# Who adds the third and fourth rotated pair: VectorE or GpSimd

## The chip, the core and the metric

The kernel runs on one core of a Trainium2 chip. The metric is the device time in microseconds (us) of one execution; smaller is better. A core has five instruction queues that run beside each other and meet only at semaphores: TensorE (PE in the profile), VectorE (DVE), ScalarE (ACT), GpSimd (POOL) and SyncE (SP), which only issues DMAs here. Each engine works through its own instructions in program order. An instruction that waits for a semaphore holds everything behind it on that engine.

## The reference

One block of a transformer on 4 sequences of 256 tokens with 256 features, in 32 bit:

```
h = layernorm(x) * (1 + ca) + sa
q = rope(h @ wq)     # 16 heads of 128
k = rope(h @ wk)     #  4 heads, each shared by 4 query heads (a group)
v = h @ wv
scores = q k^T / sqrt(128), causal, window of 129 keys
x = x + ga * (softmax(scores) @ v) @ wo
h = layernorm(x) * (1 + cb) + sb
x = x + gb * (mixture_of_64_experts(h, top 6) + shared_expert(h))
```

The rotation `rope` turns pairs of features: `y0 = x0 cos - x1 sin`, `y1 = x0 sin + x1 cos`. The weights are laid out so that the two members of a pair lie in the upper and the lower 64 partitions. A head is then rotated as `head * cos + swapped_head * sin`, where `swapped_head` has the two halves of the partitions exchanged and `sin` carries the sign.

## The kernel before

**Stages.** A batch element is one step (`row_step(b, tail)`, b = 0 to 3, about 70 us each). Each of the five engines has a `row_step` of its own, and the order of the calls in it is written out by hand. Steps 1 to 3 also carry the tail of the element before (the second layer norm, router and shared expert). After the four steps the 64 experts run in 16 groups of 4, from about 307 us to the end.

**Rotation.** In a step 10 pairs of heads are rotated, numbered r: r = 0 and 1 hold the four key heads, r = 2 and 3 the query heads of group 0, r = 4 and 5 those of group 1, and so on. A pair goes through five instructions:

- TensorE projects it into one of two banks (`project`, L1302).
- VectorE multiplies the bank by the cosines into `heads_of(r)` in SBUF (`cosines`, L820).
- ScalarE copies the bank with its halves exchanged into `swapped(r)` (`swap`, L550 and L551). This frees the bank, for which the projection after the next waits.
- GpSimd multiplies `swapped(r)` by the sines (`sines`, L462).
- The sum of the two products is made by VectorE for r < 4 (`rotate`, L826), and by GpSimd for r >= 4, in `sines` right behind its own product (L466).

The semaphores `rope_first` (VectorE's sums) and `rope_rest` (GpSimd's) count the sums; `roped(b, r)` gives the semaphore and the count that stand for a pair. It is asked by the scores of group g (L1319: pair 2g + 3, so group 0 waits for pair 3), by `swap` before it overwrites a buffer, and by SyncE once in the last step (pair 9).

**The order around the change.** TensorE's step begins: pairs 0 and 1, the first half of the output projection left from the step before (L1374), pairs 2 and 3, its second half, the two value projections (L1312), pair 4, score 0 (mask by L1323, products by L1326), pair 5, scores 1 and 2 (L1329, L1332), pair 6, the transposes of the tail's rows (`rows_t`, L1411), pair 7. The value projections lie in the same two banks as the pairs: pair 4 needs the first of them to be freed, which VectorE does in `values(b, 0)` (L849) by subtracting ScalarE's rounded copy (L562); pair 5 needs `values(b, 1)`.

VectorE's step begins: cosines 0, 1, 2, rotate 0, cosines 3, rotate 1, then `residual` (L879, reads a PSUM bank), rotate 2, values 0, `residual_add` (L885), rotate 3, values 1, then the statistics of the layer norm (L735 to L743), cosines 4, maxima 0 (L833, of score 0), the normalised rows (L746), cosines 5, `rows_modulate` (L899, L903: two sums and products in SBUF), maxima 1 and 2. `rows_t` on TensorE waits for L903. In step 0 there is no tail: a split of weights (L814) stands in the place of `residual`, and `residual_add` is absent.

GpSimd's step begins: for steps 1 to 3 two instructions on the next input, sines 0, 1, 2, 3, then a power for the layer norm (L494), sines 4, 5, 6, and products of probabilities (L474).

Of the kernel before, what the change touches and what calls it, by code (L numbers as in the profile page):

```python
# [88 lines left out]
def bass_adaln_attention_moe(nc, x, c_t, wmod, wq, wk, wv, wo, gate_t, w_gate, w_up, w_down_a, w_down_b,  # L89
                             sw_gate, sw_up, sw_down, rope, masks, small, iota_row, out):  # L90
    ctx = ExitStack()
    with ctx:
# [3 lines left out]
        def sem(name):  # L96
            return ctx.enter_context(nc.semaphore(name))
# [49 lines left out]
        def swapped(r):  # L147

            return (swap_a if r % 4 < 2 else swap_b)[:, r % 2]
# [111 lines left out]
        cos_done, swap_done, sin_done, rope_first, rope_rest = (  # L261
            sem("cos_done"), sem("swap_done"), sem("sin_done"), sem("rope_first"), sem("rope_rest"))
# [47 lines left out]
        def heads_of(r):  # L310

            return k_s[:, 2 * r:2 * r + 2] if r < 2 else q_s[:, (r // 2 - 1) % 2, 2 * (r % 2):2 * (r % 2) + 2]
# [4 lines left out]

        def roped(b, r):

            return (rope_first, 4 * b + r + 1) if r < 4 else (rope_rest, 6 * b + r - 3)  # L320

        def gathered(g):

# [109 lines left out]
        def _(pool):  # L433
# [24 lines left out]
            def sines(b, r):  # L458

                pool.wait_ge(swap_done, 10 * b + r + 1)  # L460
                sin = rope_s[:, 3 if r < 2 else 1, :]
                nc.gpsimd.tensor_tensor(swapped(r), swapped(r),  # L462
                                        sin.unsqueeze(1).to_broadcast([P, 2, SEQ]), ALU.mult).then_inc(sin_done, 1)
                if r >= 4:
                    pool.wait_ge(sin_done, 10 * b + r + 1)
                    nc.gpsimd.tensor_tensor(heads_of(r), heads_of(r), swapped(r), ALU.add)\  # L466
                      .then_inc(rope_rest, 1)

# [253 lines left out]
        def _(dve):  # L722
# [27 lines left out]
            def first_stats(b):  # L750
                dve.wait_ge(in_x0 if b == 0 else in_x, 16)
                norm_stats(pre, b * BT, var1, first_mv[:, b * BT:(b + 1) * BT], first_var[:, b * BT:(b + 1) * BT])

            def first_apply(b):
                dve.wait_ge(rstd1, b + 1)
                for t in range(BT):
                    last = norm_apply(xn_s[:, t, :], b * BT, t, first_mv[:, b * BT:(b + 1) * BT],
                                      first_rstd[:, b * BT:(b + 1) * BT])
                last.then_inc(xn_ready, 1)
# [51 lines left out]
            def split_low(k):  # L811

                dve.wait_ge(w_hi_ready, k + 1)
                V.tensor_tensor(chunk(k)[:, 1], loaded(k), chunk(k)[:, 0].bitcast(F32), ALU.subtract)\  # L814
                 .then_inc(w_lo_dve, 1)

            def cosines(b, r):
                dve.wait_ge(pj_full, PJ_USES * b + PJ_ROPE[r] + 1)
                cos = rope_s[:, 2 if r < 2 else 0, :].unsqueeze(1).to_broadcast([P, 2, SEQ])
                V.tensor_tensor(heads_of(r), pj[PJ_ROPE[r] % 2][:].rearrange("p (h s) -> p h s", h=2), cos,  # L820
                                ALU.mult).then_inc(cos_done, 1)

            def rotate(b, r):
                dve.wait_ge(sin_done, 10 * b + r + 1)
                dve.wait_ge(cos_done, 10 * b + r + 1)
                V.tensor_tensor(heads_of(r), heads_of(r), swapped(r), ALU.add).then_inc(rope_first, 1)  # L826

            def maxima(b, s):
                g, i = divmod(s, 3)
                dve.wait_ge(sc_full, 12 * b + s + 1)  # L830
                heads = GROUP if i == 0 else 2
                lo = 0 if i == 0 else GROUP + 2 * (i - 1)
                V.tensor_reduce(nmax[:, g % 2, lo:lo + heads],  # L833
                                work[WORK_SCORE[s] % 4][:].rearrange("p (h k) -> p h k", h=heads),
                                AX_X, ALU.max, negate=True).then_inc(max_done, 1)
# [11 lines left out]
            def values(b, t):  # L847
                dve.wait_ge(v_hi, 2 * b + t + 1)
                V.tensor_tensor(v_s[:, 1, t, :], pj[PJ_V[t] % 2][:], v_s[:, 0, t, :].bitcast(F32), ALU.subtract)\  # L849
                 .then_inc(v_out, 1)  # L850

            def take_probs(b, g):
                for i in range(3):
                    dve.wait_ge(trans_hi, 12 * b + 3 * g + i + 1)
                    V.tensor_tensor(prob_t[:, i, 1], work[WORK_TRANS[3 * g + i] % 4][:],  # L855
                                    prob_t[:, i, 0].bitcast(F32), ALU.subtract).then_inc(trans_out, 1)
# [157 lines left out]
            def row_step(b, tail):  # L1014

                cosines(b, 0)
                cosines(b, 1)
                if not tail:
                    split_low(CH_V)
                cosines(b, 2)  # L1020
                rotate(b, 0)
                cosines(b, 3)
                rotate(b, 1)
                if tail:
                    tail.residual()
                else:
                    split_low(CH_Q[1])
                rotate(b, 2)
                values(b, 0)
                if tail:  # L1030
                    tail.residual_add()
                rotate(b, 3)
                values(b, 1)
                if tail:
                    tail.stats()
                else:
                    first_stats(1)
                cosines(b, 4)
                maxima(b, 0)
                if tail:  # L1040
                    if not tail.shared:
                        tail.keep_gate()
                    tail.rows()
                else:
                    split_low(4)
                cosines(b, 5)
                if tail:
                    tail.rows_modulate()
                else:
                    first_apply(1)  # L1050
                maxima(b, 1)
                maxima(b, 2)
                if tail:
                    tail.take_h()
                cosines(b, 6)
                if not tail:
                    take_modulation(0)
                inverses(b, 0)
                cosines(b, 7)
                if tail:  # L1060
                    tail.top6()
                maxima(b, 3)
                if tail and tail.shared:
                    tail.shared_hidden(0)
                if not tail:
                    first_take(1)
                maxima(b, 4)
                if tail:
                    tail.scores()
                else:  # L1070
                    split_low(5)
                maxima(b, 5)
                if tail and tail.shared:
                    tail.shared_hidden(1)
                cosines(b, 8)
                inverses(b, 1)
                cosines(b, 9)
                take_probs(b, 0)
                if tail:
                    tail.take_key()  # L1080
                else:
                    first_stats(2)
                maxima(b, 6)
                maxima(b, 7)
                if not tail:
                    split_low(6)
                take_mix(b, 0)
                if tail and tail.shared:
                    tail.shared_hidden(2)
                maxima(b, 8)  # L1090
                if tail:
                    tail.first_round(0)
                else:
                    take_modulation(1)
                    split_low(7)
                take_probs(b, 1)
                maxima(b, 9)
                inverses(b, 2)
                maxima(b, 10)
                maxima(b, 11)  # L1100
                take_mix(b, 1)
                if tail:
                    tail.first_round(1)
                else:
                    first_stats(3)
                take_probs(b, 2)
                inverses(b, 3)
                if not tail:
                    first_apply(2)
                    split_low(8)  # L1110
                take_mix(b, 2)
                if tail:
                    tail.first_round(2)
                else:
                    first_take(2)
                    first_apply(3)
                    split_low(9)
                take_probs(b, 3)
                if tail:
                    tail.first_round(3)  # L1120
                    if tail.shared:
                        tail.shared_out()
                take_mix(b, 3)
                if not tail:
                    first_take(3)
# [592 lines left out]
```

## Time and profile before

| | us |
|---|---|
| median of 3 runs (lowest to highest) | 397.88 (397.17 to 397.89) |
| the profiled execution | 397.88 |
| its span | 396.1 |
| TensorE busy | 363.6 |
| VectorE busy | 278.4 |
| ScalarE busy | 195.2 |
| GpSimd busy | 161.1 |

The span runs from the first to the last instruction that the profile shows; 1.78 us of the profiled execution lie around it. Busy times of different engines overlap and don't add up. A row of the timeline gives the start and the duration of an instruction (or of several alike, xN), and in brackets the idle time of the engine before it and whose event ended that. On VectorE the next instruction is often shown to start up to 0.1 us before the one ahead of it ends.

### The profile page before, as it was taken

The page shows a single profiled execution, that of the slowest core. Times are in us where ns is not written, and L with a number is a line of the kernel's source. Part 1 is how long each engine was busy: PE and PEld are TensorE (multiplying, and loading weights), DVE is VectorE, ACT ScalarE, POOL GpSimd, SP SyncE. Part 2 cuts the span into 40 slices and gives each one's busy share as a digit, 9 for nine tenths or more (in the row PEclk, how much of TensorE's full clock was granted, in tenths as well). Part 3 has the DMA queues.
Part 4 walks back from the last instruction along what each step waited for, and adds up shares of the span by engine and source line. Part 5 has one row for each costly group of instructions (what it writes and reads, how often), then busy time and mean ns, then how long its engine had stood idle before and what let it go on. Part 6 is the DMA issues. An engine that isn't in the chain of part 4 may idle for free.

```text
span 396.1 us, 7663 instructions
## 1 busy us (share of the span) xinstructions
PE 363.6 (92%) x2645; PEld 294.8 (74%) x2647; DVE 278.4 (70%) x581; ACT 195.2 (49%) x562; POOL 161.1 (41%) x138
## 2 busy tenths in 40 slices
PE   8879899899899999989999999899998799999994
PEld 4667677698787899878789988788876356666663
DVE  3899788969986675898667599767678554343344
ACT  2755966343757733375773347766311233333330
POOL 3548763523847242375724237843200732220002
PEclk9999999999999999999999999899999999999998
DMA  8990001000000001000000100197778499999943
GB/s 266 385 334 3 2 0 56 0 2 0 4 33 2 0 2 54 0 0 33 0 0 0 55 0 2 46 378 266 271 270 309 127 395 371 359 361 351 362 132 108
DMA packets 20771, 52.85 MB, mean 133 GB/s; under 512 B 2852, under 2 KB 9732, under 8 KB 20744
## 3 DMA queue, kind: packets, MB, share of 16 engines
q1 hardware_dynamic: 19288, 49.22, 35.4%
q0 software_dynamic: 768, 2.62, 2.0%
q10 hardware_dynamic: 688, 0.66, 0.5%
q8 instruction: 16, 0.26, 0.3%
q14 instruction: 11, 0.09, 0.1%
HBM read 50.11 MB, written 2.38 MB: 133 GB/s over the span
## 4 chain that ended last, share of the span: by engine, by line
PE 43%; DVE 25%; issue 17%; POOL 8%; ACT 5%; DMA 1%; DVEq 1%; POOLq 0%; ACTq 0%
PE bank L1571 7%; PE bank L1374 6%; PE bank L1612 5%; PE bank L1359 4%; PE bank L1302 4%; DVE nmax L833 3%; ACT area L574 3%; PE bank L1332 3%; POOL rotation L462 2%; POOL area L474 2%; PE bank L1626 2%; DVE area L820 2%; PE bank L1622 2%; PE bank L1348 2%; DVE area L826 2%
## 5 line engine op out<-in xcount | busy, mean ns | idle before, releaser
L574 ACT ACTIVATE area<-bank,nmax 128x128 f32<-128x128 f32 (+1 forms) x128 | 52.3, 422 | 33.2 <-DVE nmax L833 33.0
L1302 PE MATMUL bank<-h_cur,weights 128*128 128x256 f32 x456 | 63.8, 293 | 4.9 <-DVE mixing L849 3.7
L1302 PEld LDWEIGHTS bank<-h_cur,weights 128*128 128x128 f32 x456 | 58.1, 194 | 10.2 <-DVE mixing L849 5.4
L474 POOL TENSOR_TENSOR area<-area,rinv 128x512 f32<-128x512 f32 x32 | 37.1, 1180 | 45.2 <-DVE rinv L839 45.2
L462 POOL TENSOR_TENSOR rotation<-rotation 128x512 f32<-128x512 f32 x24 | 33.3, 1393 | 52.8 <-ACT rotation L551 52.6
L1374 PE MATMUL bank<-weights,split_s 128*128 128x256 f32 x384 | 50.3, 286 | 1.5 <-DVE split_s L861 1.3
L1374 PEld LDWEIGHTS bank<-weights,split_s 128*128 128x128 f32 x384 | 47.3, 191 | 3.5 <-issue 2.8
L820 DVE TENSOR_TENSOR area<-bank,rotation 128x512 f32<-128x512 f32 x40 | 27.4, 685 | 15.0 <-PE bank L1302 14.1
L1359 PE MATMUL bank<-mixing 128*128 128x512 f32 x144 | 37.4, 404 | 0.3 <-DVE mixing L855 0.3
L833 DVE TENSOR_REDUCE nmax<-bank 128x2 f32<-128x512 f32 (+1 forms) x48 | 31.9, 678 | 6.6 <-PE bank L1332 6.6
L855 DVE TENSOR_TENSOR mixing<-bank,mixing 128x512 fp32r<-128x512 f32 x48 | 30.1, 682 | 6.8 <-ACT mixing L583 6.6
L526 POOL DMA_INDIRECT area<-rows_d,tok_i x16 | 17.0, 1062 | 43.4 <-DVE w_slot L1182 25.2
L1184 DVE SCALAR_TENSOR_TENSOR area<-area,bank 128x176 f32<-128x176 f32 x16 | 5.4, 337 | 41.2 <-ACT area L703 41.2
L1571 PE MATMUL bank<-split_s 128*128 128x256 f32 x256 | 34.2, 287 | 0.0
L861 DVE TENSOR_TENSOR split_s<-bank,split_s 128x512 fp32r<-128x512 f32 x32 | 21.2, 686 | 16.7 <-ACT split_s L589 16.7
L1332 PE MATMUL bank<-area 128*128 128x256 f32 x128 | 32.8, 378 | 0.0
L1571 PEld LDWEIGHTS bank<-split_s 128*128 128x128 f32 x256 | 31.5, 190 | 0.4 <-issue 0.4
L589 ACT ACTIVATE split_s<-bank 128x512 fp32r<-128x512 f32 x32 | 18.4, 606 | 26.6 <-PE bank L1359 26.6
L1359 PEld LDWEIGHTS bank<-mixing 128*128 128x128 f32 x144 | 26.5, 188 | 5.8 <-issue 0.6
L583 ACT ACTIVATE mixing<-bank 128x512 fp32r<-128x512 f32 x48 | 25.3, 603 | 7.6 <-PE bank L1348 7.4
L550 ACT ACTIVATE rotation<-bank 64x512 f32<-64x512 f32 x24 | 14.3, 595 | 27.3 <-DVE area L820 27.1
L1332 PEld LDWEIGHTS bank<-area 128*128 128x128 f32 x128 | 24.3, 190 | 4.4
(161 smaller groups left out, 681.6 us busy)
## 6 DMA issues: line engine op xcount, KB each, us to landing
slots<-in_w_gate SPq DMA_DIRECT2D x11, 704.0 KB, 7.7
slots<-in_w_up SPq DMA_DIRECT2D x11, 704.0 KB, 10.1
slots<-in_w_down_a SPq DMA_DIRECT2D x11, 512.0 KB, 12.7
slots<-in_w_down_b SPq DMA_DIRECT2D x22, 96.0 KB, 13.3
rotation<-in_w_gate SPq DMA_DIRECT2D x3, 704.0 KB, 11.5
rotation<-in_w_up SPq DMA_DIRECT2D x3, 704.0 KB, 13.2
slots<-in_wq SPq DMA_DIRECT2D x4, 512.0 KB, 10.2
slots<-in_wo SPq DMA_DIRECT2D x4, 512.0 KB, 10.4
```

The costliest lines, as they stand in the source:

```text
L462: nc.gpsimd.tensor_tensor(swapped(r), swapped(r), sin.unsqueeze(1).to_broadcast([P, 2, SEQ]), ALU.mult).then_inc(sin_done, 1)
L474: nc.gpsimd.tensor_tensor(probs, probs, rinv[:, g % 2, GROUP:].unsqueeze(2).to_broadcast([P, GROUP, P]), ALU.mult).then_inc(norm_far, 1)
L574: last = nc.scalar.activation(dst[:, g % 2, h, :], scores[:, n * w:(n + 1) * w], ACT.Exp, bias=nmax[:, g % 2, col:col + 1], accum_out=psum ...
L583: nc.scalar.activation(prob_t[:, i, 0], work[WORK_TRANS[3 * g + i] % 4][:], ACT.Copy)\
L820: V.tensor_tensor(heads_of(r), pj[PJ_ROPE[r] % 2][:].rearrange("p (h s) -> p h s", h=2), cos, ALU.mult).then_inc(cos_done, 1)
L833: V.tensor_reduce(nmax[:, g % 2, lo:lo + heads], work[WORK_SCORE[s] % 4][:].rearrange("p (h k) -> p h k", h=heads), AX_X, ALU.max, negate= ...
L855: V.tensor_tensor(prob_t[:, i, 1], work[WORK_TRANS[3 * g + i] % 4][:], prob_t[:, i, 0].bitcast(F32), ALU.subtract).then_inc(trans_out, 1)
L1302: last = mm(dst[:, i * SEQ:(i + 1) * SEQ], by_feature(k)[:, u, c, h * HD:(h + 1) * HD], h_cur[:, v, c, :], start=(c == u == v == 0), stop= ...
L1332: last = mm(dst[:, n * SEQ:(n + 1) * SEQ], q_s[:, g % 2, 2 * (i - 1) + n, P:SEQ], k_s[:, g, :], start=False, stop=True, skip_group_check=True)
L1359: last = mm(dst[:], v_s[:, u, kt, g * HD:(g + 1) * HD], prob_t[:, i, v, :], start=(kt == u == v == 0), stop=(kt == t and u == 1))
L1374: last = mm(wo_bank[:, t * D:(t + 1) * D], mix_s[:, g % 2, t, u, h * P:(h + 1) * P], w[:, v, h, :], start=(g == t == h == u == v == 0), st ...
L1571: last = mm(at, place[v][:, t * P:(t + 1) * P], part[:], start=False, stop=True, skip_group_check=True)
```

## The change

GpSimd now makes the sums of the pairs 2 and 3 too, each right behind its own product, so that only the two pairs of keys are summed by VectorE. VectorE's `rotate(b, 2)` and `rotate(b, 3)` are gone, and `values(b, 0)` follows `residual` directly, `values(b, 1)` follows `residual_add`. The counts in `roped` follow. GpSimd also waits for VectorE's cosine product by name (`cos_done`) ahead of each of its sums; ScalarE's swap, for which it waits anyway, already comes after that product.

```diff
         def roped(b, r):
-            return (rope_first, 4 * b + r + 1) if r < 4 else (rope_rest, 6 * b + r - 3)
+            return (rope_first, 2 * b + r + 1) if r < 2 else (rope_rest, 8 * b + r - 1)
...
                 nc.gpsimd.tensor_tensor(swapped(r), swapped(r),
                                         sin.unsqueeze(1).to_broadcast([P, 2, SEQ]), ALU.mult).then_inc(sin_done, 1)
-                if r >= 4:
+                if r >= 2:
                     pool.wait_ge(sin_done, 10 * b + r + 1)
+                    pool.wait_ge(cos_done, 10 * b + r + 1)
                     nc.gpsimd.tensor_tensor(heads_of(r), heads_of(r), swapped(r), ALU.add)\
                       .then_inc(rope_rest, 1)
...
                     tail.residual()
                 else:
                     split_low(CH_Q[1])
-                rotate(b, 2)
                 values(b, 0)
                 if tail:
                     tail.residual_add()
-                rotate(b, 3)
                 values(b, 1)
```

## Rows read from the trace of the kernel before

**Rows 1.** Waits of TensorE: instruction waiting, whom for, us in total, times, longest.
```profile
PE bank L1302 <- DVE mixing L849: 3.7, 4, 1.6
PE bank L1411 <- DVE row_s L903: 3.1, 4, 1.0
```
**Rows 2.** Timeline of VectorE, step 2: start, duration, line, tiles [idle before].
```profile
159.45 0.68 DVE L826 TENSOR_TENSOR area<-area,rotation 128x512 f32<-128x512 f32 x1
...
161.31 1.77 DVE L826 TENSOR_TENSOR area<-area,swap_b 128x512 f32<-128x512 f32 x1 [0.26 <-POOL swap_b L462]
163.00 0.68 DVE L849 TENSOR_TENSOR mixing<-bank,mixing 128x512 fp32r<-128x512 f32 x1
163.60 0.68 DVE L885 TENSOR_TENSOR x_s<-x_s,tail_s 128x512 f32 x1
164.47 0.69 DVE L826 TENSOR_TENSOR area<-area,swap_b 128x512 f32<-128x512 f32 x1 [0.19 <-DVE x_s L885]
165.08 0.68 DVE L849 TENSOR_TENSOR mixing<-bank,mixing 128x512 fp32r<-128x512 f32 x1
...
167.57 0.68 DVE L833 TENSOR_REDUCE nmax<-bank 128x4 f32<-128x512 f32 x1
...
168.81 0.68 DVE L820 TENSOR_TENSOR area<-bank,rotation 128x512 f32<-128x512 f32 x1
169.41 1.45 DVE L899 TENSOR_TENSOR row_s<-row_s,mod_s 128x512 f32<-128x512 f32 x1
170.90 1.66 DVE L903 TENSOR_TENSOR row_s<-row_s,mod_s 128x512 f32<-128x512 f32 x1
```
**Rows 3.** Timeline of TensorE, step 2.
```profile
163.74 1.69 PE L1302 MATMUL bank<-h_cur,weights 128*128 128x256 f32 x12 [0.75 <-DVE mixing L849]
165.30 0.40 PE L1323 MATMUL bank<-mask_s 128*128 128x512 bf16 x1
...
166.34 1.68 PE L1302 MATMUL bank<-h_cur,weights 128*128 128x256 f32 x12
...
172.61 0.66 PE L1411 MATMUL bank<-mask_s,row_s 128*128 128x128 f32 x4 [0.97 <-DVE row_s L903]
...
176.94 1.13 PE L1385 MATMUL bank<-h_t,swg_s 128*128 128x256 f32 x4 [0.29 <-DVE lg L919]
```
**Rows 4.** Timeline of GpSimd, step 2.
```profile
159.48 3.06 POOL L462 TENSOR_TENSOR swap_b<-swap_b,rotation 128x512 f32<-128x512 f32 x2 [1.58 <-ACT swap_b L551]
...
169.04 1.27 POOL L462 TENSOR_TENSOR rotation<-rotation 128x512 f32<-128x512 f32 x1 [1.23 <-ACT rotation L551]
170.39 1.61 POOL L466 TENSOR_TENSOR area<-area,rotation 128x512 f32<-128x512 f32 x1
171.96 1.72 POOL L462 TENSOR_TENSOR rotation<-rotation 128x512 f32<-128x512 f32 x1
```
**Rows 5.** GpSimd's sums (L466), whole span: duration ns min/median/max.
```profile
L466 POOL TENSOR_TENSOR area<-area,rotation x16: 1270/1282/2155, 30.2 to 260.7; 128x512 f32<-128x512 f32 x16
```
**Rows 6.** Timeline of ScalarE, step 2: the first rounded copy of the values.
```profile
161.66 0.60 ACT L562 ACTIVATE mixing<-bank 128x512 fp32r<-128x512 f32 x1 [0.82 <-PE bank L1312]
```
**Rows 7.** Timeline of GpSimd, step 3.
```profile
229.15 3.00 POOL L462 TENSOR_TENSOR swap_b<-swap_b,rotation 128x512 f32<-128x512 f32 x2 [1.58 <-ACT swap_b L551]
```
**Rows 8.** Timeline of TensorE, step 3.
```profile
233.35 1.70 PE L1302 MATMUL bank<-h_cur,weights 128*128 128x256 f32 x12 [0.61 <-DVE mixing L849]
...
241.96 0.66 PE L1411 MATMUL bank<-mask_s,row_s 128*128 128x128 f32 x4 [0.72 <-DVE row_s L903]
```
**Rows 9.** Timeline of VectorE, step 3: its second value subtraction.
```profile
234.54 0.68 DVE L849 TENSOR_TENSOR mixing<-bank,mixing 128x512 fp32r<-128x512 f32 x1
```
**Rows 10.** Timeline of GpSimd, step 0.
```profile
18.66 1.58 POOL L462 TENSOR_TENSOR swap_b<-swap_b,rotation 128x512 f32<-128x512 f32 x1
```
**Rows 11.** Timeline of VectorE, step 0.
```profile
20.72 1.21 DVE L814 TENSOR_TENSOR weights<-slots,weights 128x1024 fp32r<-128x1024 f32 x1
```
**Rows 12.** Timeline of TensorE, step 0.
```profile
25.82 0.40 PE L1323 MATMUL bank<-mask_s 128*128 128x512 bf16 x1
```

## The prediction, made before the result was known

> **What bounds the kernel now.** I read four views in this order. The busy times say that TensorE works in most of the span, but that share is an average, so the question is only where it stops. The waits of TensorE [rows 1] answer that: of all its waits, two belong to the stretch that the change touches, and each comes once in a step. TensorE waits for the subtraction of the first values (L849) before it projects pair 4: 3.7 us over four steps. It waits for VectorE's modulated rows (L903) before their transposes: 3.1 us over four steps. So in this stretch VectorE sets the end and TensorE stands behind it twice. The timelines of one step, of VectorE, TensorE and GpSimd, then show why VectorE is late [rows 2 to 4]. I work in step 2; step 1 is taken as its like, since both are passes of one loop.
>
> VectorE's rotate 2 takes 1.77 us, where rotate 1 takes 0.68 [rows 2]. It was issued at 161.31, while GpSimd's second product was running; that pair of products ends at 159.48 + 3.06 = 162.54 [rows 4], and rotate 2 ends at 163.08, 0.54 later. The same is seen behind the sums L899 and L903: L899 ends at 170.86, 0.55 behind the GpSimd product that ended at 170.31, L903 at 172.56, 0.56 behind the GpSimd sum that ended at 172.00. GpSimd pays too: its sum issued at 170.39 ends 1.14 after L899, its product issued at 171.96 ends 1.12 after L903 [rows 2, 4]. So a VectorE instruction with two SBUF operands and a GpSimd one take turns, whole instructions at a time. I use: VectorE ends 0.55 after the GpSimd instruction that it met, GpSimd 1.14 after the VectorE one; undisturbed a sum costs VectorE 0.68 and GpSimd 1.27 to 1.28 [rows 2, 4, 5].
>
> **The change, part by part (step 2).** Rotate 2 and rotate 3 leave VectorE, 1.77 + 0.69 busy us. Two sums of 1.27 come to GpSimd.
>
> GpSimd. Rotate 1 ends at 160.13 and product 2, which met it, 1.14 later at 161.27 (rotate 2 was released then, at 161.31). Sum 2 waits for its own product; such a wait shows as 170.39 - 170.31 = 0.08 [rows 4]. It runs 161.35 to 162.62. Product 3 is now queued behind it: 162.60 to 163.87, where it ended at 162.54 before. Its input is there: the two products ran without a gap [rows 4].
>
> VectorE. The first values are ready for it when ScalarE's copy ends, 161.66 + 0.60 = 162.26 [rows 6]. VectorE is free then (`residual` reads PSUM and ended before 161.31, when rotate 2 was issued), so values 0 runs 162.31 to 162.99 instead of 163.00 to 163.68: 0.69 earlier. `residual_add` (L885) has two SBUF operands. It was issued with GpSimd idle and took 0.68; now it is issued at 162.91, inside product 3, and ends at 163.87 + 0.55 = 164.42. Values 1 starts at 164.34 instead of 165.08, 0.74 earlier; its input is there, since the second value projection ends at 163.74 - 0.75 = 162.99 [rows 3] and ScalarE needs 0.6 for it.
>
> GpSimd again: sum 3 is issued at 163.95, meets `residual_add` and ends at 164.42 + 1.14 = 165.56. Rotate 3 ended at 165.16 [rows 2].
>
> TensorE. Pair 4 starts 0.06 behind values 0, at 163.05 instead of 163.74, and takes 165.30 - 163.74 = 1.56 [rows 3], to 164.61. Score 0 needs pair 3. Before, it found it done; now it waits for sum 3 until 165.62, against 165.30. So the stall of 0.75 ahead of pair 4 goes, one of 1.0 ahead of score 0 comes, and TensorE is 0.32 late here. What is behind it on TensorE (pair 5, scores 1 and 2, pair 6) is late by the same.
>
> Does this reach VectorE? It does not: maxima 0 needs score 0, which takes 166.34 - 165.30 = 1.04 [rows 3], so ends at 166.66; VectorE, 0.74 early, comes to it at 166.83 (167.57 before). Cosines 5 wait for pair 5, which ends 1.5 after its start of 166.66; they may slip from 168.07 to 168.25 (168.81 before). That costs nothing, as L899 meets GpSimd's product 4 in any case, and that product, fed through cosines 4 and the swap, is 0.74 early. The pattern of turns repeats and L903 ends at 171.82 instead of 172.56. TensorE's pair 6 ended at 172.61 - 0.97 = 171.64, now at 171.96: the transposes start at 171.96, 0.65 early. The stall of 0.97 is what pays. Behind it TensorE waits for VectorE again, 0.29 at 176.94 [rows 3], and VectorE is 0.74 early: **0.74 saved in step 2, and as much in step 1.**
>
> Step 3. Product 2 alone ends at 229.15 + 1.27 = 230.42; rotate 1 meets it; sum 2 takes the turn that product 3 had and ends at 232.15 [rows 7]. Product 3 ends at 233.42, `residual_add` at 233.97, sum 3 at 235.11. Score 0 then starts at 235.17 against 233.35 + 1.56 = 234.91, 0.26 late, and the stall of 0.72 at the transposes covers that [rows 8]. Values 1 starts at 233.89 instead of 234.54 [rows 9]: **0.65 saved.**
>
> Step 0. Product 2 ends at 20.24 [rows 10], rotate 1 at 20.79, sum 2 at 21.93, the weight split, which is issued at 20.72 and takes 1.21 alone [rows 11], about 1.1 after that, at 23.0; product 3 at 24.15; sum 3, undisturbed for want of a `residual_add`, at 25.50. Score 0 starts at 25.56 against 25.82 [rows 12]: **0.25 saved.** Its long stall (the 1.6 of [rows 1]) mostly moves to score 0.
>
> The two waits by name that GpSimd gets ahead of its sums are the unseen cost. `cos_done` has long been reached, so nothing stalls. Below, a gain can't come of an added wait: 0. Above I take the whole visible cost of a semaphore step on GpSimd, 0.08 per sum, two of them ahead of score 0: TensorE would be 0.5 late instead of 0.32, still under the 0.97 of cover. I take 0. The sum itself isn't shown on GpSimd at this place: between 1.27 and 2.155 us [rows 5], and I take 1.27 and the turns counted, as its median is 1.282.
>
> Sum: 2 x 0.74 + 0.65 + 0.25 = 2.4 us. The profiled execution is at 397.88 (span 396.1, 1.78 around it), which is the median too: **395.5 us.**
>
> **The rivals.**
> - *GpSimd becomes the bound of score 0 (slower).* Each sum lasts the longest that [rows 5] has, 2.155: sum 3 then ends at 165.56 + 2 x 0.88 = 167.3 and TensorE is 2.1 late. The stall of 0.97 gives back that much, so 1.1 is lost; VectorE's maxima 0 come at 168.5, 0.9 late, so nothing returns. Three steps at about 1.0, and step 0 about 1.5 (it has 0.25 in hand): 402.4. It decides once sum 3 ends later than about 166.4, when maxima 0 reach their old 167.57. For it: four GpSimd instructions now stand in a row between rotate 1 and score 0. Against: only one VectorE instruction with two SBUF operands is left in that stretch. The Trainium skill, "GPSIMD Engine Reference", "Engine selection", says that an elementwise add belongs to VectorE because GpSimd is about twice as slow with two inputs; the trace agrees (1.28 against 0.68), and the rule speaks for this rival.
> - *It comes to nothing.* Sum 3 ends about 0.9 later than I have it (one long sum, or another order of turns). Then VectorE's lead is gone at maxima 0 and the transposes start as before: 397.9.
> - *No collision (faster still).* `residual_add` gets its turn ahead of product 3, or they don't meet. It would then end near 163.6, VectorE would be about 1.4 early, sum 3 would end near 165.2, TensorE would be on time at score 0 and the whole 0.97 could go: about 1.0 in each of three steps and 0.25, so 394.6. Against: product 3 starts 0.3 us before `residual_add` is issued, and [rows 2, 4] show no VectorE instruction that passed a running GpSimd one. The Trainium skill, "SBUF — State Buffer", "SBUF: two separate sides", calls the shared pair of ports an exclusive lock, held for a whole instruction; the rows agree with it, and it speaks against this rival.
>
> **How the numbers follow.** Forecast 0.56, no collision 0.10, nothing 0.20, GpSimd the bound 0.14. About 0.2% (0.8 us) is what a measurement of this kernel can tell from no change. Faster 0.66, same 0.20, slower 0.14. The forecast's own range is 394.7 to 396.9. To hold 8 in 10 the range takes in the case without collision and the one of no change: 394.0 to 398.2.
>
> **What would show it.** In the trace after: TensorE's wait for L849 nearly gone in steps 1 to 3, a new wait of about 1 us ahead of score 0 for GpSimd's sum, the wait for L903 at about 0.1 instead of 0.97, `residual_add` at about 1.5 us instead of 0.68, sum 3 at about 1.6. In step 2 the distance from the first projection to the transposes should shrink by 0.65. I am wrong if score 0 starts 0.8 us later than before or more against the same first projection, if maxima 0 wait for it, or if VectorE's lead is eaten by L899 and L903, should they meet GpSimd in another order.

## The result, and the profile after

The median went from 397.88 us to 395.6 us (9 runs of each); the ratio is 0.9942, with a 95% interval of 0.9915 to 0.997. A second series gave 397.97 and 395.25, ratio 0.9932 (0.991 to 0.9954). The change makes the kernel faster by some 2.5 us (2.3 and 2.7 by the medians), and the forecast of 395.5 holds. Part of that agreement is luck, as the sums below show. The profiled execution took 395.66 us, its span 392.6.

The first part of the page gives busy time, share of the span and instructions of each engine. Eight sums have changed engines: VectorE had 278.4 us in 581 instructions before, GpSimd 161.1 in 138. VectorE is 5.2 us less busy, GpSimd 12.3 more.

```profile
PE 362.8 (92%) x2647; PEld 293.3 (75%) x2647; DVE 273.2 (70%) x573; ACT 194.9 (50%) x562; POOL 173.4 (44%) x146
```
The waits of TensorE (who waits, whom for, us in total, times, longest) show the exchange that was forecast.

```profile
PE bank L1322 <- POOL area L467: 2.9, 4, 1.0
PE bank L1301 <- DVE mixing L850: 1.1, 1, 1.1
```
The wait ahead of pair 4 for the first values was 3.7 us in four steps [rows 1]; 1.1 us is left, once, in step 0. A wait of score 0 for GpSimd's sum of pair 3 has come in, 0.3 to 1.0 us in each step. The wait of the rows' transposes for VectorE, 3.1 us before [rows 1], is no longer among the long ones.

The timelines of step 2 (start, duration, line, tiles, idle before) say how. VectorE:

```profile
158.52 0.68 DVE L827 TENSOR_TENSOR area<-area,rotation 128x512 f32<-128x512 f32 x1
...
161.37 0.69 DVE L850 TENSOR_TENSOR mixing<-bank,mixing 128x512 fp32r<-128x512 f32 x1 [1.24 <-ACT mixing L563]
161.97 1.54 DVE L886 TENSOR_TENSOR x_s<-x_s,tail_s 128x512 f32 x1
163.64 0.69 DVE L850 TENSOR_TENSOR mixing<-bank,mixing 128x512 fp32r<-128x512 f32 x1
...
166.13 0.68 DVE L834 TENSOR_REDUCE nmax<-bank 128x4 f32<-128x512 f32 x1
...
168.13 1.29 DVE L900 TENSOR_TENSOR row_s<-row_s,mod_s 128x512 f32<-128x512 f32 x1
169.46 1.67 DVE L904 TENSOR_TENSOR row_s<-row_s,mod_s 128x512 f32<-128x512 f32 x1
```
GpSimd in the same stretch:

```profile
158.55 1.80 POOL L462 TENSOR_TENSOR swap_b<-swap_b,rotation 128x512 f32<-128x512 f32 x1 [1.59 <-ACT swap_b L552]
160.43 1.28 POOL L467 TENSOR_TENSOR area<-area,swap_b 128x512 f32<-128x512 f32 x1
161.67 1.29 POOL L462 TENSOR_TENSOR swap_b<-swap_b,rotation 128x512 f32<-128x512 f32 x1
163.04 1.60 POOL L467 TENSOR_TENSOR area<-area,swap_b 128x512 f32<-128x512 f32 x1
```
TensorE, from the first value projection on:

```profile
159.15 2.91 PE L1311 MATMUL bank<-weights,h_cur 128*128 128x512 f32 x12
162.11 1.68 PE L1301 MATMUL bank<-h_cur,weights 128*128 128x256 f32 x12
164.77 0.40 PE L1322 MATMUL bank<-mask_s 128*128 128x512 bf16 x1 [0.97 <-POOL area L467]
...
171.18 0.66 PE L1410 MATMUL bank<-mask_s,row_s 128*128 128x128 f32 x4
...
175.51 1.13 PE L1384 MATMUL bank<-h_t,swg_s 128*128 128x256 f32 x4 [0.28 <-DVE lg L920]
```
The four instructions of GpSimd follow each other (product 2, sum 2, product 3, sum 3). Pair 4 starts without the idle 0.75 of [rows 3], because the values need no rotation ahead of them any more. `residual_add` (L886) met product 3 and took 1.54 instead of the 0.68 of [rows 2]; sum 3 met it in turn and took 1.60. The transposes at 171.18 have no idle time in front, where they had 0.97 [rows 3]. VectorE still releases them, as own wait later shows below: L904 ends at 169.46 + 1.67 = 171.13, about when TensorE has finished pair 6. The wait at the shared gate stays (0.28, before 0.29).

To compare whole steps I take the distance between the first value projections (L1312 before, L1311 after) of neighbouring steps in TensorE's timeline; for step 3, the distance to the first shared gate product behind the four steps (L1385 at 288.08 before, L1384 at 284.94 after). The first value projections of steps 2 and 3 before are these (after, step 3 has its own at 228.42):

```profile
160.08 2.91 PE L1312 MATMUL bank<-weights,h_cur 128*128 128x512 f32 x12
...
229.83 2.91 PE L1312 MATMUL bank<-weights,h_cur 128*128 128x512 f32 x12
```

| us | step 0 | step 1 | step 2 | step 3 | sum gained |
|---|---|---|---|---|---|
| before | 71.68 | 69.76 | 69.75 | 58.25 | |
| after | 71.44 | 69.21 | 69.27 | 56.52 | |
| gained | 0.24 | 0.55 | 0.48 | 0.53 up to the transposes | 1.80 |
| forecast | 0.25 | 0.74 | 0.74 | 0.65 | 2.38 |

Step 3 gained another 1.20 behind the transposes. That isn't the chain of waits that the change moved: it is TensorE's clock in these two executions. The stretches of 9 us in which it differs (window, length, busy time and count of each engine, granted clock, DMA share, GB/s) read, for the kernel before,

```profile
249.00:258.00 9.00, 7.02 (x43) 6.36 (x43) 6.94 (x14) 7.35 (x23) 7.03 (x7) 0.81 0.22 70
```
and after:

```profile
247.00:256.00 9.00, 6.87 (x49) 6.00 (x48) 8.15 (x16) 7.34 (x23) 7.03 (x7) 1.00 0.34 112
```
A projection of the same form of 12 matmuls took in that stretch, before,

```profile
253.03 2.88 PE L1302 MATMUL bank<-h_cur,weights 128*128 128x256 f32 x12
```
and after:

```profile
251.08 1.67 PE L1301 MATMUL bank<-h_cur,weights 128*128 128x256 f32 x12
```
The span is 396.1 - 392.6 = 3.50 shorter: 1.80 by the steps as forecast, 1.20 by the clock in step 3, 0.28 in the last tail, 0.14 ahead of step 0, 0.08 in the experts. The last three are not explained, and of them the 0.14 isn't in the second pair of traces (step 0 begins at 18.43 and 18.45 there). Against that, 395.66 - 392.6 = 3.06 us lie around the span, 1.78 before. So 3.50 - 1.28 = 2.22 is the difference of the two profiled executions.

Neither the 1.20 of the clock nor the 1.28 around the span is seen in the runs as a whole. In the second series, 23 runs of the kernel before and 12 of the changed one, the mean granted clock is nearly the same (0.9935 and 0.9942), and so is the time around the span (2.20 and 2.26 us on average). The mean span is 2.69 shorter there (395.76 and 393.07). The waits in the steps (1.82 in the traces of that series) and the stretch behind them (0.37) make up 2.2 of it; the rest is open.

### The profile page after: what moved, and what is told of

Its sections match the earlier page's. It is cut to its first block, busy times and chain, and to the rows that moved or that the text cites. A ratio compares the mean times of both kernels' runs of the same rounds, so it can differ in the third digit from the quotient of the medians.

```text
span 392.6 us, 7680 instructions
## 1 busy us (share of the span) xinstructions
PE 362.8 (92%) x2647; PEld 293.3 (75%) x2647; DVE 273.2 (70%) x573; ACT 194.9 (50%) x562; POOL 173.4 (44%) x146
## 3 DMA queue, kind: packets, MB, share of 16 engines
HBM read 50.11 MB, written 2.38 MB: 134 GB/s over the span
## 4 chain that ended last, share of the span: by engine, by line
PE 44%; DVE 19%; issue 17%; POOL 14%; ACT 4%; DMA 1%; DVEq 0%; POOLq 0%; ACTq 0%
PE bank L1570 7%; PE bank L1373 6%; PE bank L1611 5%; PE bank L1358 4%; PE bank L1301 4%; POOL rotation L462 4%; POOL swap_b L462 3%; POOL area L467 3%; POOL area L475 3%; PE bank L1331 3%; ACT area L575 2%; PE bank L1625 2%; DVE nmax L834 2%; PE bank L1621 2%; PE bank L1347 2%
## 5 line engine op out<-in xcount | busy, mean ns | idle before, releaser
L1301 PE MATMUL bank<-h_cur,weights 128*128 128x256 f32 x456 | 62.6, 289 | 2.4 <-DVE mixing L850 1.1
L1301 PEld LDWEIGHTS bank<-h_cur,weights 128*128 128x128 f32 x456 | 57.0, 191 | 7.6 <-DVE mixing L850 2.9
L462 POOL TENSOR_TENSOR swap_b<-swap_b,rotation 128x512 f32<-128x512 f32 x16 | 22.8, 1422 | 9.7 <-ACT swap_b L552 9.6
```

The lines of the kernel that those rows point to most:

```text
L462: nc.gpsimd.tensor_tensor(swapped(r), swapped(r), sin.unsqueeze(1).to_broadcast([P, 2, SEQ]), ALU.mult).then_inc(sin_done, 1)
L1301: last = mm(dst[:, i * SEQ:(i + 1) * SEQ], by_feature(k)[:, u, c, h * HD:(h + 1) * HD], h_cur[:, v, c, :], start=(c == u == v == 0), stop= ...
```

## The experiments

All edits are made to the changed kernel. The table has what was measured; ratios are to the kernel before on the same chip, and the two rows without a ratio are single runs. Steps as above; those of step 3 hold the clock's differences too. Where the edits move a pair between the engines, the counts in `roped` follow, and score 0 waits for both of its pairs; the code shown leaves that out.

| kernel | step 0 | step 1 | step 2 | step 3 | time, us | ratio (95%) |
|---|---|---|---|---|---|---|
| pair 3 alone | 71.63 | 69.58 | 69.60 | 57.88 | 398.11 | 1.0009 (0.9979 to 1.004) |
| pair 2 alone | 69.53 | 69.90 | 69.92 | 57.08 | 395.63 | 0.997 (0.9944 to 0.9996) |
| residual first | 71.39 | 69.56 | 69.58 | 58.65 | 396.84 | 0.9989 (0.9964 to 1.0015) |
| no sums | 68.67 | 68.41 | 68.41 | 55.99 | 390.63 | 0.9855 (0.9816 to 0.9894) |
| own wait later | 71.18 | 69.00 | 69.04 | 57.50 | 394.6 | 0.99 (0.9866 to 0.9933) |
| step 0 by halves | 69.25 | 69.55 | 69.26 | 58.01 | 394.26 | 0.9876 (0.9831 to 0.9921) |
| delayed sum | 71.45 | 69.33 | 69.31 | 58.49 | 396.91 | |
| no named wait | 71.47 | 69.26 | 69.26 | 56.54 | 394.57 | |
| both edits | 69.52 | 69.03 | 69.05 | 57.54 | 393.88 | 0.9884 (0.985 to 0.9918) |
| turns apart | 69.5 | 69.6 | 70.53 | 56.92 | 395.24 | 0.9939 (0.9914 to 0.9964) |

**The change by halves.** Pair 3 alone on GpSimd:
```diff
-                if r >= 2:
+                if r >= 3:
...
+                rotate(b, 2)
                 values(b, 0)
```


> GpSimd adds only pair 3; rotate 2 is back on VectorE ahead of the first values. Measure: step 2 from its first projection to that of step 3, which is 69.78 us before and 69.30 after the change. Theory A (what pays is VectorE's lead behind the second values; it comes from pair 3's sum, since its wait for residual_add and its own 0.7 us go, while rotate 2 fills time in which VectorE waits for ScalarE): 69.3, all of the gain, with the first wait of TensorE (0.75 at pair 4) back and no wait at score 0. Rival (each sum taken from VectorE is worth half): 69.55. Time of the run about 395.8 by A.

Pair 2 alone:
```diff
-                if r >= 2:
+                if r == 2 or r >= 4:
...
                     tail.residual_add()
+                rotate(b, 3)
                 values(b, 1)
```


> GpSimd adds only pair 2; rotate 3 is back on VectorE behind residual_add; score 0 waits for both pairs. Theory A: GpSimd's sum puts product 3 off by 1.3 us, residual_add meets it, rotate 3 and the second values come when they came before: step 2 at 69.8, no gain, and the time as before (397.9), although TensorE's wait at pair 4 is gone. Rival (half each): 69.55, about 396.7.

Pair 3 alone gains 0.17 a step, not the 0.45 or so that I expected; pair 2 alone loses 0.15, where I expected no gain; together they gain 0.5. So the halves don't add up, and neither half carries the change by itself. Why the first fell short stands in its VectorE timeline:

```profile
163.14 1.16 DVE L886 TENSOR_TENSOR x_s<-x_s,tail_s 128x512 f32 x1
164.42 0.69 DVE L850 TENSOR_TENSOR mixing<-bank,mixing 128x512 fp32r<-128x512 f32 x1
```
and in that of TensorE:

```profile
163.27 1.70 PE L1302 MATMUL bank<-h_cur,weights 128*128 128x256 f32 x12 [0.75 <-DVE mixing L850]
...
171.96 0.66 PE L1413 MATMUL bank<-mask_s,row_s 128*128 128x128 f32 x4 [0.81 <-DVE row_s L904]
```
Both old waits are there. `residual_add` met GpSimd's sum here too and took 1.16 instead of 0.68. It ends at 163.14 + 1.16 = 164.30, and the second values start 0.12 *behind* that, while neighbours without a wait between them start some 0.08 *ahead* of the end (163.00 + 0.68 = 163.68, next 163.60, [rows 2]). This is the first sight of the wait that I had left out.

Unexpected: with pair 2 alone, step 0 is 2 us shorter than in any kernel so far. It is followed up below.

**Residual first.** Is it the turn of `residual_add` with product 3 that holds VectorE?
```diff
-                values(b, 0)
                 if tail:
                     tail.residual_add()
+                values(b, 0)
```


> The changed kernel with residual_add moved ahead of the first values, into VectorE's wait of 1.2 us for ScalarE. It then meets product 2 or sum 2 instead of product 3, and the second values follow the first when ScalarE's copy is there, 0.9 us earlier. Theory A (VectorE's lead sets the step): step 2 at 68.4 to 68.7 against 69.30, the run 1.5 to 2.5 us under the changed kernel. Rival B (since the change, sum 3 on GpSimd sets the step: TensorE has no wait between score 0 and the rows' transposes): 69.2 to 69.3, no gain, as sum 3 ends when it did.

Both expectations missed: the steps are 0.3 longer. `residual_add` met nothing, and the statistics came earlier, but VectorE's timeline shows how the lead was lost:

```profile
159.84 0.69 DVE L886 TENSOR_TENSOR x_s<-x_s,tail_s 128x512 f32 x1 [0.18 <-DVE tail_s L880]
162.26 0.69 DVE L850 TENSOR_TENSOR mixing<-bank,mixing 128x512 fp32r<-128x512 f32 x1 [0.67 <-ACT mixing L563]
...
165.73 0.69 DVE L834 TENSOR_REDUCE nmax<-bank 128x4 f32<-128x512 f32 x1 [0.84 <-PE bank L1325]
166.34 2.73 DVE L747 TENSOR_SCALAR row_s<-x_s,mv,rstd 128x256 f32 x2
```
with GpSimd's:

```profile
166.28 1.29 POOL L462 TENSOR_TENSOR rotation<-rotation 128x512 f32<-128x512 f32 x1 [1.20 <-ACT rotation L552]
167.65 1.27 POOL L467 TENSOR_TENSOR area<-area,rotation 128x512 f32<-128x512 f32 x1
```
VectorE waited 0.84 for score 0, and then its two instructions for the normalised rows met product 4 and sum 4: 2.73 us instead of 0.73. Removing one meeting moved the next one to a costlier place, so this run doesn't say what the meeting by itself costs.

**No sums.** What do the two sums still cost on GpSimd? Here they are left out, so the scores of group 0 use pairs without their sine part.
```diff
-                if r >= 2:
+                if r >= 4:
```


> The changed kernel without the sums of pairs 2 and 3 (left out: those queries are only multiplied by the cosines); score 0 waits for product 3. It shows what the sums still cost on GpSimd. Worked out from the rows: values 1 lead by 1.36 us against before instead of 0.5, score 0 finds its input, step 2 at 68.4, three steps at 0.9 less than the changed kernel: about 393. If the sums cost nothing where they stand now (their wait wholly hidden), 69.3.

68.41, as worked out. `residual_add` takes 0.68 and score 0 starts with no wait:

```profile
159.50 0.40 PE L1324 MATMUL bank<-mask_s 128*128 128x512 bf16 x1
...
166.19 0.66 PE L1412 MATMUL bank<-mask_s,row_s 128*128 128x128 f32 x4 [0.34 <-DVE row_s L906]
```
So the sums on GpSimd still cost 69.24 - 68.41 = 0.83 a step; on VectorE they cost 69.75 - 68.41 = 1.34.

**Own wait later.** `residual_add` is followed by a wait of VectorE for its own result, which only the statistics need, one instruction further on.
```diff
                     self.step.done(V.tensor_tensor(self.tiles, self.tiles, tmp_s[:], ALU.add))
-                    self.step.wait()
...
                 def stats(self):
+                    self.step.wait()
+                    alone(dve, dve_passed)
```
(`alone` counts up a semaphore that nothing waits for.)

> The changed kernel with one wait moved: residual_add no longer waits for its own end; that wait stands ahead of the statistics, behind the second values. Theory (the term of 0.74 us a step came out at 0.5 because that own wait, 0.13 behind residual_add's end where I had the next instruction 0.08 ahead of it, now stands in front of the second values): values 1 start 0.2 us earlier against the second value projection, and steps 1 and 2 fall from 69.24 to about 69.05. Rival (sum 3 on GpSimd sets the step, VectorE's lead is worth no more): 69.24 as in the changed kernel.

69.00 and 69.04: the expectation holds. VectorE's timeline:

```profile
160.78 1.53 DVE L886 TENSOR_TENSOR x_s<-x_s,tail_s 128x512 f32 x1
162.24 0.68 DVE L850 TENSOR_TENSOR mixing<-bank,mixing 128x512 fp32r<-128x512 f32 x1
```
`residual_add` still takes its turn behind product 3 (1.53), but the values start 0.07 ahead of its end, where they started 0.13 behind (161.97 + 1.54 = 163.51, then 163.64). That is 0.20 us, and 0.21 to 0.23 a step. VectorE then keeps the lead: its second modulating instruction ends 11.74 behind the first value projection, 11.98 in the changed kernel, and the transposes start at 11.80 instead of 12.03. Step 0, which the edit doesn't touch, came out 0.26 shorter as well; see the next run.

**Step 0 by halves.** In step 0 only, pair 3 goes back to VectorE (pair 2 stays on GpSimd).
```diff
-                if r >= 2:
+                if r >= 4 or r == 2 or (r == 3 and not (isinstance(b, int) and b == 0)):
...
                     tail.residual_add()
+                else:
+                    rotate(b, 3)
```


> The changed kernel, but in step 0 VectorE adds pair 3 itself (as in the run with pair 2 alone on GpSimd); steps 1 to 3 as changed. Theory (step 0 fell by 2 us in that run because its later instructions on VectorE, L800 and L843, no longer meet GpSimd's product and sum, and that depends only on step 0's own order): step 0, from its first value projection to that of step 1, at 69.5 instead of 71.44, steps 1 and 2 at 69.24, the run 2 us under the changed kernel, about 0.990 to 0.992 of the kernel before. Rival (the 2 us came from score 0 waiting for no GpSimd sum later on too, or from a chance of that one run): step 0 at 71.4.

69.25, 2.2 us less, and about 1.9 of that is the edit's. The second value projection of step 0 started 2.02 behind the first here, 2.34 in the changed kernel. With own wait later it started 2.07 behind, and step 0 was 0.26 shorter without an edit in it. In the three other kernels with this order in step 0 (pair 2 alone, both edits, turns apart) it started at 2.31 to 2.35, and step 0 took 69.50 to 69.53. What moved it isn't settled.

VectorE's timeline of step 0, of the changed kernel,

```profile
35.26 1.46 DVE L800 SCALAR_TENSOR_TENSOR mod_s<-h_t 4x256 f32<-4x256 f32 x1
...
36.86 1.53 DVE L843 TENSOR_TENSOR area<-area,rinv 128x512 f32<-128x512 f32 x1
```
beside its GpSimd,

```profile
35.16 1.28 POOL L462 TENSOR_TENSOR swap_b<-swap_b,rotation 128x512 f32<-128x512 f32 x1 [0.95 <-ACT swap_b L552]
36.52 1.33 POOL L467 TENSOR_TENSOR area<-area,swap_b 128x512 f32<-128x512 f32 x1
```
and VectorE's with step 0 by halves:

```profile
34.57 0.41 DVE L804 SCALAR_TENSOR_TENSOR mod_s<-h_t 4x256 f32<-4x256 f32 x1
...
35.13 0.69 DVE L847 TENSOR_TENSOR area<-area,rinv 128x512 f32<-128x512 f32 x1
```
with the GpSimd product that the first of them had met:

```profile
35.18 1.77 POOL L466 TENSOR_TENSOR swap_b<-swap_b,rotation 128x512 f32<-128x512 f32 x1 [1.38 <-ACT swap_b L556]
```
TensorE is 0.74 earlier at score 0 (24.80 instead of 25.54, with no wait; both steps begin at 18.5), so VectorE issues its small product (4 x 256) at 34.57 instead of 35.26, and GpSimd's product comes only at 35.18, behind it. Two meetings that cost 1.05 and 0.84 are gone. TensorE's first rows' transposes then start 1.23 earlier, and a projection further on 2.26 earlier (40.53 instead of 42.79). Step 1 of this kernel is 0.3 longer than in the changed one; that wasn't followed, and with both edits below it isn't seen.

**Delayed sum.** How much later may sum 3 come? A product of a spare tile (128 x 160) is put on GpSimd ahead of it.
```diff
                 if r >= 2:
+                    if r == 3:
+                        nc.gpsimd.tensor_tensor(spare, spare, spare, ALU.mult)
```


> The changed kernel with one more GpSimd product, 160 columns of a spare tile, between product 3 and sum 3 (about 0.4 us of work that nothing reads). Sum 3 and with it score 0 come 0.4 to 0.5 later. If TensorE's cover of 0.97 were still there, steps 1 and 2 stay at 69.24. By my reading the cover is used up (no wait is left at the rows' transposes) and VectorE comes to maxima 0 only 0.25 after score 0: steps 1 and 2 at 69.4 to 69.7.

TensorE's timeline:

```profile
165.06 0.40 PE L1326 MATMUL bank<-mask_s 128*128 128x512 bf16 x1 [1.38 <-POOL area L471]
...
175.47 1.13 PE L1388 MATMUL bank<-h_t,swg_s 128*128 128x256 f32 x4 [0.24 <-DVE lg L924]
```
The product met `residual_add` in the place of sum 3. Score 0 waits 0.41 longer (1.38), but the step takes only 0.08 longer (69.32), between the two expectations (69.24, and 69.4 to 69.7). The first of VectorE's two modulating instructions (L900 in the changed kernel) met GpSimd's product later in its course and took 0.98 instead of 1.29:

```profile
168.42 0.98 DVE L904 TENSOR_TENSOR row_s<-row_s,mod_s 128x512 f32<-128x512 f32 x1
```
A delay ahead of a meeting is partly taken up in it.

**No named wait.** The wait for `cos_done` ahead of each of GpSimd's sums is taken out.
```diff
                     pool.wait_ge(sin_done, 10 * b + r + 1)
-                    pool.wait_ge(cos_done, 10 * b + r + 1)
```


> The changed kernel without GpSimd's wait by name for the cosine product (it is implied by ScalarE's swap). I took its cost as 0: steps 1 and 2 at 69.24, the gap between GpSimd's product and its sum 0.08 as before. If it costs issue time: the gap shorter by up to 0.08 and the steps by up to 0.16.

69.26 in both steps (69.21 and 69.27 with it): the named wait costs nothing that can be seen in this single run.

**Both edits**, own wait later and step 0 by halves, together; beside it the change and the kernel before once more.

> The two improvements together: in step 0 VectorE adds pair 3 itself, and residual_add's own wait stands behind the second values. If they add: step 0 (from its first value projection to that of step 1) at 69.0 to 69.3, steps 1 and 2 at 69.0, step 3 0.2 shorter: about 2.8 us under the changed kernel, about 0.986 of the kernel before. If the own wait moves the turns in step 1 again: steps 1 and 2 at 69.24 or over.

> The changed kernel again, unaltered, for comparison on the same chip. Steps 1 and 2 at 69.2 as in its first trace; the run at 0.994 of the kernel before. Open: whether TensorE's granted clock falls in step 3, as it did in the trace of the kernel before and not in the first one of the changed kernel; if it does, step 3 is 1 to 2 us longer.

> The kernel before again, unaltered, one trace. Steps 1 and 2 at 69.75. If the fall of the clock in step 3 is a matter of the single execution, it may be absent here, and from its first value projection to the last shared gate product step 3 takes about 57.1 us instead of 58.25; if it belongs to the kernel, 58.25 again.

By the steps the gains add: 69.52, 69.03, 69.05 (for step 0, 69.0 to 69.3 was expected, from the 69.25 of the run before). At 393.88 against 397.97, ratio 0.9884 (0.985 to 0.9918), it is faster than both kernels, but by 1.4 us under the changed kernel where 2.8 were expected. Its trace shows two stretches of 9 us with a granted clock of 0.81, one in step 3 (57.54, where the changed kernel's 56.52 had no fall) and one at 301 to 310 us, where the changed kernel has 1.00 in both of its traces. The repeat of the change had the same steps as the first time (71.43, 69.23, 69.27), and the repeat of the kernel before had too (71.71, 69.74, 69.76), so differences of 0.1 us between steps 1 and 2 can be read; step 0 can shift by 0.3 by itself, as seen above.

**Turns apart.** Could the two modulating instructions escape their meetings as well? On top of both edits, GpSimd waits for them before its product 4.
```diff
+                if tail:
+                    pool.wait_ge(h2_ready, b)
                 sines(b, 4)
```


> The run with both improvements, and GpSimd's product 4 put off in steps 1 to 3 until VectorE's L904 has ended, so that L900 and L904 meet no GpSimd instruction. Theory (their turns with product 4 and sum 4 set the end of the rows on VectorE): both take 0.7 us instead of 1.1 to 1.7, L904 ends about 1.9 us earlier, VectorE's waits by TensorE later in the step shrink, and steps 1 and 2 fall below 69.0, to 68.4 to 68.8, unless score 3 comes to wait for sum 5 on GpSimd, about 0.5 late. Rival (since the change TensorE alone sets the step up to the rows, and nothing behind them waits): 69.0 or more.

A miss. VectorE's timeline shows both without a meeting:

```profile
166.79 0.68 DVE L908 TENSOR_TENSOR row_s<-row_s,mod_s 128x512 f32<-128x512 f32 x1
167.51 0.69 DVE L912 TENSOR_TENSOR row_s<-row_s,mod_s 128x512 f32<-128x512 f32 x1
...
170.25 0.69 DVE L923 COPY h_t<-bank 128x512 f32<-128x512 f32 x1 [0.85 <-PE bank L1422]
```
but TensorE's that nothing came of it:

```profile
169.61 0.60 PE L1422 MATMUL bank<-mask_s,row_s 128*128 128x128 f32 x4
...
174.15 0.40 PE L1334 MATMUL bank<-mask_s 128*128 128x512 bf16 x1 [1.68 <-POOL area L471]
```
TensorE comes to the transposes no earlier, so the 1.35 us that VectorE saved turn into a wait of 0.85 for them, and the first score of the next group waits 1.68 for GpSimd's late sum (0.5 was expected). The steps are 69.6 and 70.53.

## Why the prediction was right, and what in it was mis-sized

**The mechanism** came out by its steps. Counted from the step's first value projection (160.08 before, 159.15 after), in us, step 2:

| | forecast | after |
|---|---|---|
| values 0 start | 2.23 | 2.22 |
| `residual_add` ends | 4.34 | 4.36 |
| values 1 start | 4.26 | 4.49 |
| score 0 starts | 5.54 | 5.62 |
| second modulating instruction ends (L903, L904 after) | 11.74 | 11.98 |
| transposes start | 11.88 | 12.03 |

`residual_add` took 1.54 for a forecast of 1.51, sum 3 1.60 for 1.61, score 0 waited 0.97 for 1.0. The rule of turns (0.55 and 1.14 us behind the other's end) carried all of them.

**The mis-sized term** is the third line: "Values 1 starts at 164.34 instead of 165.08, 0.74 earlier". I let it start 0.08 ahead of `residual_add`'s end. But the wait of VectorE for its own sum stands between the two, and the values started 0.13 behind it. The row was there to be read: rotate 3 came at 164.47, 0.19 behind the end of `residual_add` at 164.28, with `[0.19 <-DVE x_s L885]` beside it [rows 2]. Before, rotate 3 was the instruction that paid this; with rotate 3 gone, values 1 does. 0.21 in three steps is 0.63, and 2.38 - 1.80 = 0.58 is what is missing. Moving the wait by one instruction gave back 0.21 to 0.23 a step, so this is shown, not only argued. With the wait moved, the forecast's own numbers come out: values 1 start at 4.29, the second modulating instruction ends at 11.74, and steps 1 and 2 gain 0.76 and 0.71.

On such waits the Trainium skill says, in "VectorE: DVE Perf Modes", "The DRAIN you can't avoid", of a chain of eight copies, that "the semaphore costs nothing extra". Here a wait cost 0.20 us, the difference between a start 0.13 behind the end and one 0.07 ahead of it; the measurement decides for this kernel.

**Step 0** gave 0.24 for 0.25, though not quite as I had it. I let its long stall of 1.6 mostly move to score 0; 1.05 of it stayed ahead of pair 4, and score 0 waits 0.30, by the first line here. Counted from the first value projection, score 0 is only 0.14 earlier (7.04 instead of 7.18).

```profile
25.54 0.39 PE L1322 MATMUL bank<-mask_s 128*128 128x512 bf16 x1 [0.30 <-POOL area L467]
...
233.72 0.40 PE L1322 MATMUL bank<-mask_s 128*128 128x512 bf16 x1 [0.65 <-POOL area L467]
...
240.02 0.66 PE L1410 MATMUL bank<-mask_s,row_s 128*128 128x128 f32 x4
```
What I didn't look for there was what else could be had in step 0 (some 1.9 us). **Step 3** gave 0.53 for 0.65; its transposes (last line) have no idle time, where they had 0.72 [rows 8].

**The total** was met by luck: in the profiled pair other differences made up for 0.42 of the 0.58, 0.50 in the stretches outside the four steps, 1.20 by the clock, and -1.28 around the span. None of these was in the forecast.

**The rivals.** *GpSimd the bound* fell: the sums took 1.28 and 1.60, and sum 3 ended 5.49 behind the first value projection, where this rival needed 166.4 - 160.08 = 6.3. *Nothing* fell too, as sum 3 ended where I had it (5.48); its own condition, a sum 0.9 later, came in no run. The sign that I gave for being wrong, score 0 starting 0.8 later than before, was set too low: the delayed sum reached that (0.40 + 0.41) with 0.4 a step still gained. *No collision* fell at `residual_add`'s 1.54. The meeting is real. What avoiding it alone would be worth, for which I gave 1.0 a step, isn't shown: residual first avoided it, met others and lost, and in no sums the two sums are gone as well (1.34 a step).

## What to carry to other kernels

Where two engines take turns at whole instructions, price an edit by who meets whom after it: a lead of half a microsecond can remove a meeting or make one, and the two halves of a change then don't add up. Before a start time is written down, look for waits of an engine for its own result, and move each behind the last instruction that doesn't need it. Once a stall is gone, check that the engine which comes next is early too; freeing VectorE alone gave nothing when TensorE wasn't there to use it.

## What the runs showed of the hardware that I had not expected

**Small instructions pay the whole turn.** A product of 4 x 256 on VectorE took 1.46 us instead of 0.41 when it was issued 0.10 behind a GpSimd product, and the two normalised-row instructions of 128 x 256, with one tile as input, took 2.73 instead of 0.73. The Trainium skill, "SBUF — State Buffer", "SBUF: two separate sides", calls the shared ports a lock that one instruction holds to its end, whichever started first. These rows agree with it, and show that a small instruction can wait as long as a large one (1.05 us more here, 1.09 for rotate 2 in [rows 2]). No semaphore joins these instructions, so VectorE and GpSimd meet at more than semaphores.

**The clock in step 3.** Both traces of the kernel before show a granted clock of 0.81 over 9 us, so part of that stretch at 1.2 GHz and not 2.4, behind a stall of TensorE of 1.69 us. The changed kernel has a stall of 1.68 in the same place and keeps 1.00, in both of its traces and without the named wait. Of the other experiments, pair 2 alone, no sums and turns apart show no fall there; pair 3 alone, residual first, delayed sum, own wait later, step 0 by halves and both edits do. It costs 1.2 us where it comes, about half of what the change brings. It doesn't belong to the kernel alone. The traced run before has a mean granted clock of 0.996 with this fall in it (396.1 us of span, second trace); two of the 23 runs of that kernel in the second series have 0.999, which leaves no room for such a fall (spans 394.6 and 394.7). Of the changed kernel's 12 runs there five have 0.988 to 0.991, so they have more falls than its traces, whose mean is 0.996. What decides it isn't settled by these runs; it also blurs the times of kernels whose steps differ by less than that.
